# Two attention layers and two MLPs in one launch: three stages in another order, the quantised block turned in fp32, and zero products in TensorE's waits

**Profile.** The page is one execution under the profiler, slowest core; times in us unless marked ns, Lnnn a source line. Parts: engine busy times, 40 slices in busy tenths (PEclk is TensorE's granted clock), DMA queues, the critical chain, the costliest instruction groups (busy, mean ns, idle before and its releaser), DMA issues.

```text
span 230.0 us, 5332 instructions; the slowest of 8 cores (223.4 to 230.0 us)
## 1 busy us (share of the span) xinstructions
PE 203.3 (88%) x2197; PEld 163.7 (71%) x2201; DVE 146.8 (64%) x267; ACT 94.5 (41%) x190; POOL 106.4 (46%) x104
## 2 busy tenths in 40 slices
PE   7697979989999999797979699999787989797994
PEld 2577667757978879485758479998686768693852
DVE  0148968676659596969694347998574276523392
ACT  2163242617163554746555124131295223322372
POOL 4125983956487777765576701874163500000000
PEclk9899888998899999999999999999999999659799
DMA  6599999991135005140000076973000000000001
GB/s 134 165 368 298 349 318 276 317 334 53 23 162 172 14 0 182 34 164 0 3 3 0 1 250 163 351 207 117 0 0 3 0 1 6 3 6 0 0 0 46
DMA packets 6327, 26.02 MB, mean 113 GB/s; under 512 B 752, under 2 KB 2752, under 8 KB 4512
## 3 DMA queue, kind: packets, MB, share of 16 engines
q1 hardware_dynamic: 5312, 23.19, 31.3%
q0 software_dynamic: 704, 2.13, 3.1%
q10 hardware_dynamic: 288, 0.37, 0.6%
HBM read 25.42 MB, written 0.26 MB: 112 GB/s over the span
## 4 chain that ended last, share of the span: by engine, by line
PE 63%; DVE 13%; POOL 9%; issue 7%; ACT 5%; DMA 2%; POOLq 0%; DVEq 0%
PE banks L1015 11%; PE banks L423 10%; PE banks L435 6%; PE banks L526 3%; PE banks L118 3%; PE banks L473 3%; PE banks L556 2%; POOL rstd L345 2%; POOL w_lo L319 2%; PE banks L496 2%; PE banks L1403 2%; PE banks L1360 2%; PE banks L1684 2%; PE banks L1417 2%; POOL es_lo L336 1%
## 5 line engine op out<-in xcount | busy, mean ns | idle before, releaser
L319 POOL TENSOR_TENSOR w_lo<-w_lo_raw,w_hi 128x1024 fp32r<-128x1024 f32 x11 | 26.4, 2402 | 0.1
L633 ACT ACTIVATE w_hi<-w_lo_raw 128x1024 fp32r<-128x1024 f32 x18 | 18.9, 1049 | 1.1 <-DMA w_lo_raw<-in_w_slices 1.1
L118 PE MATMUL banks<-zeros 128*128 128x512 bf16 x57 | 16.6, 435 | 1.6 <-POOL zeros L304 1.3
L998 POOL DMA_INDIRECT we_own<-in_we,expert_rows x8 | 10.6, 1325 | 14.2 <-DMA w1r<-in_w1i 12.1
L526 PE MATMUL banks<-ogT_s,wo 128*128 128x128 f32 x128 | 17.0, 279 | 0.0
L330 POOL TENSOR_TENSOR turned<-turn_x1c,turn_x2s 128x512 f32<-128x512 f32 x7 | 9.1, 1300 | 15.1 <-DVE turn_x2s L757 15.1
L526 PEld LDWEIGHTS banks<-ogT_s,wo 128*128 128x128 f32 x128 | 15.6, 194 | 0.6 <-ACT ogT_s L625 0.5
L435 PE MATMUL banks<-w_lo_raw,hs_f 128*128 128x512 f32 x32 | 16.1, 625 | 0.0
L423 PE MATMUL banks<-hs_f,w_lo_raw 128*128 128x256 f32 x64 | 15.2, 384 | 0.0
L780 DVE RECIPROCAL enz<-banks 128x128 f32<-128x128 f32 x16 | 15.0, 945 | 0.0
L625 ACT ACTIVATE ogT_s<-banks,gn_half 128x512 f32<-128x512 f32 x8 | 5.5, 687 | 20.8 <-PE banks L473 20.8
(11 more groups left out here) (259 smaller groups left out, 602.5 us busy)
## 6 DMA issues: line engine op xcount, KB each, us to landing
w_lo_raw<-in_w_slices SPq DMA_DIRECT2D x12, 1024.0 KB, 8.4
tern_raw<-in_w SPq DMA_DIRECT2D x3, 768.0 KB, 11.1
wo<-in_wo SPq DMA_DIRECT2D x1, 2048.0 KB, 24.5
wo<-in_att_w SPq DMA_DIRECT2D x1, 1536.0 KB
w1r<-in_w1i SPq DMA_DIRECT2D x1, 1408.0 KB, 9.4
w_lo_raw<-in_w_slices SPq DMA_DIRECT2D x2, 512.0 KB, 5.7
w2r<-in_w2i SPq DMA_DIRECT2D x1, 704.0 KB, 4.4
v_s<-in_ws2b SPq DMA_DIRECT2D x1, 384.0 KB, 5.4
```

Of the source, the lines that this page charges most:

```text
L118: pe.matmul(bank, m.zeros[:, 0:P], m.zeros[:, :], start=True, stop=True)
L319: pool.tensor_tensor(low_part(n, 1), raw(n, 1), high(n, 1).bitcast(F32), ALU.subtract).then_inc(w_low_b, 1)
L633: act.activation(high(n, half), raw(n, half), ACT.Copy).then_inc(w_first, 1)
L998: pool.indirect_dma_start(m.we[:, b, :], None, a["we"], bass.IndirectOffsetOnAxis(ap=m.expert_row[:, b:b + 1], axis=0)).then_inc(experts_i ...
```

**Old kernel.**

| | before |
|---|---|
| time, median of 3 runs | 235.67 us (233.58 to 245.8) |
| the profiled execution: its time | 231.82 us |
| its span on the core shown (core 0, the slowest) | 230.0 us |
| spans of the 8 cores | 223.4 to 230.0 us |
| mean granted TensorE clock, by core | 0.938 to 0.988 |
| busy: TensorE, its weight loads, VectorE, ScalarE, GpSimd | 88%, 71%, 64%, 41%, 46% |
| chain of waits: TensorE, VectorE, GpSimd, issue, ScalarE, DMA | 63%, 13%, 9%, 7%, 5%, 2% |
| zero products (`warm`, line 118) | 57 shown, 16.6 us busy |

**Task.**

```python
x = x + attn0(einsum('bct,bcd->bdt', x, w[itok]))      # 16 heads of 128, 64 slots
x = x + ffn0(lora_mlp(x, ada0))                         # below
x = x + attn1(lora_linear(x, ada1))                     # 16 heads of 16, causal softmax
x = x + ffn1(expert_linear(x, expert))                  # below

# attn0
s = clip(hs @ Ws1.T @ Ws2.T + bs2, -32, 32); z = cumlogsumexp(s, 2); es, enz = exp(s), exp(-z)
A = where(tril, (rope(q) @ rope(k).T) * scale, 0)
qv = softmax(enz * (A @ es)); W2 = where(tril, (qv * enz) @ es.T, 0)
o = W2 @ v
y = (rmsnorm(o) * g_norm * silu(g)) @ Wo.T

# lora_mlp: gate, up and down each with base + low rank of the sequence's adapter
h = silu(lora(x, Wg, Ag, Bg)) * lora(x, Wu, Au, Bu); z = lora(h, Wd, Ad, Bd)

# ffn0: ternary weights
tern(w) = clip(round(w / mean(abs(w))), -1, 1) * mean(abs(w))
y = (silu(z @ tern(w1).T) * (z @ tern(w3).T)) @ tern(w2).T

# ffn1: rows quantised to integers of -127..127, and scaled back
q(v) = round(v / s) * s, s = max(max(abs(v)) / 127, 1e-8)
h = silu(gate) * up;  gate, up = split(q(x) @ q(w_gate_up).T)
y = q(h) @ q(w_down).T
```

**Patch.**

- First attention: the slice "low" moves from the end of the order to the place ahead of the "gu" slices, and "b" ahead of the second of them. The last step's products are reordered; its normalisation, turns, copies and output products go by halves, GpSimd waits for the normalisation before its last two low parts, and the third sum over ternary weights comes after it.
- Adapter and ternary MLP: TensorE waits for fewer slices at first; the adapter products and the first ternary gates run on the high part before the low part is there; the gates of the third ternary pair run ahead of all down products; ScalarE and VectorE follow in another order, and ScalarE's row scalings are spread otherwise.
- Last block: the quantised rows are turned ahead of the residual; the tanh and the product after it go by the banks; the hidden block stays in fp32 with `RND` added, is turned in fp32, and `RND` is taken off in the copy that makes it bf16; before, ScalarE took it off first and TensorE turned bf16.
- Zero products: 15, 2, 8, 4 become 20, 2, 6, 1 in the first attention, and 3 and 5 come in there at new places; 0, 1 and 3 before the ternary down products; 4 and 2 in the second attention; 10, 7, 2 in the last block become 1 (new place), 2, 4, 1.

```diff
-WARM_FIRST, WARM_HS, WARM_OG, WARM_Y = 15, 2, 8, 4
+WARM_FIRST, WARM_HS, WARM_OG, WARM_Y = 20, 2, 6, 1
+WARM_K, WARM_V = 3, 5
...
 ORDER = [("qk", 0), ("qk", 1), ("vg", 0), ("qk", 2), ("vg", 1), ("qk", 3), ("vg", 2), ("vg", 3),
-         ("gu", 0), ("gu", 1), ("b", 0), ("wd", 0), ("low", 0)]
+         ("low", 0), ("gu", 0), ("b", 0), ("gu", 1), ("wd", 0)]
 SLICES = len(ORDER)
...
                 rotate(i + 1 + FIRST)
+            if i == LAST:
+                pool.wait_ge(last_og, 2)
             low(LEAD + i)
...
         def turn_og(i):
-            pe.wait_ge(esT_ev, min(i + 2, STEPS))
+            pe.wait_ge(esT_ev, i + 2)
+            pe.wait_ge(o_norm, i + 1)
+            turn(TB, og, HQ, ogT_tr)
+        def turn_last(half):
+            pe.wait_ge(last_og, half + 1)
+            turn((TB, TA)[half], og[:, half * 2 * P:(half + 1) * 2 * P], 2, ogT_tr)
+        def heads_out(i, part=(0, HQ)):
             if i == LAST:
-                pe.wait_ge(last_og, 1)
-            else:
-                pe.wait_ge(o_norm, i + 1)
-            turn(TB, og, HQ, ogT_tr)
-        def heads_out(i, part=(0, HQ)):
-            if part[0] == 0:
+                pe.wait_ge(ogT_ev, i + 1 + part[0] // 2)
+            elif part[0] == 0:
                 pe.wait_ge(ogT_ev, i + 1)
...
         quarter(0, 1, x2_mm)
+        warm(pe, m, OO, WARM_K)
         pe.wait_ge(hs_second, 1)
...
         slots(1)
+        warm(pe, m, OO, WARM_V)
         x1(FIRST)
...
             turn_p(i)
-            if one and i + FIRST >= TURNS:
-                running(i + 1)
             if i >= 2:
...
                 warm(pe, m, OO, WARM_STEP)
+            if one and i + FIRST >= TURNS:
+                running(i + 1)
             slot_weights(i)
+            if i == LAST:
+                heads_out(i - 2, (2, HQ))
+                values(i)
             if i >= 1:
                 turn_og(i - 1)
-            if i >= 2:
+            if 2 <= i < LAST:
                 heads_out(i - 2, (2, HQ))
...
                 scores(i + 1)
-            values(i)
+                values(i)
             if one:
...
         warm(pe, m, AW, WARM_OG)
-        turn_og(LAST)
+        for half in range(2):
+            turn_last(half)
         warm(pe, m, AW, WARM_Y)
-        heads_out(LAST)
+        for half in range(2):
+            heads_out(LAST, (2 * half, 2 * half + 2))
...
             if now:
-                w_high(LEAD + i, 1)
+                if i < LAST:
+                    w_high(LEAD + i, 1)
                 square(i)
...
                 g_t(i + 1)
+        w_high(SLICES - 2, 1)
+        for half in range(2):
+            cols = slice(half * 2 * P, (half + 1) * 2 * P)
+            copy(ogT_s[:, LAST % 2, cols], (TB, TA)[half][:, 0:2 * P], ogT_tr, LAST + 1 + half, ogT_ev, scale=s.gn_half[:, 0:1])
         w_high(SLICES - 1, 1)
-        ogT_out(LAST)
...
             dve.wait_ge(o_gate, STEPS)
-            dve.tensor_tensor(heads(og[:, :]), heads(og[:, :]), s.rstd[:, :].unsqueeze(2).to_broadcast([P, HQ, DK]),
-                              ALU.mult).then_inc(last_og, 1)
+            for half in range(2):
+                x, own = heads(og[:, :])[:, 2 * half:2 * half + 2, :], s.rstd[:, 2 * half:2 * half + 2]
+                dve.tensor_tensor(x, x, own.unsqueeze(2).to_broadcast([P, 2, DK]), ALU.mult).then_inc(last_og, 1)
...
                 w_low(MLP_FROM + i)
-            if LAST - 4 < i < LAST:
+            if LAST - 4 < i < LAST - 1:
                 size(i - LAST + 3)
...
         last_norm()
+        size(2)
     done = Kit()
...
 WARM_X0 = 5
+WARM_F = 0, 1, 3
...
-    ROW_JOBS = [[], row_jobs[0:1], row_jobs[1:2], [], row_jobs[2:6], row_jobs[6:10], row_jobs[10:]]
+    ROW_JOBS = [[], row_jobs[0:1], row_jobs[1:2], [], row_jobs[2:6], row_jobs[6:8], row_jobs[8:10], row_jobs[10:]]
...
+        def f_gates_by_part():
+            for part in range(2):
+                pe.wait_ge((z_first, z_second)[part], 1)
+                for n, (tern, done) in enumerate(((t1, gate_mm), (t3, up_mm))):
+                    for e in range(2):
+                        for c in range(KD):
+                            q = pe.matmul((GB, UB)[n][A_PAIRS % 2][:, e * TOK:(e + 1) * TOK], tern[:, c, e * P:(e + 1) * P],
+                                          zT[part][:, c, :], start=(part == e == c == 0), stop=(part == e == c == 1))
+                    if part == 1:
+                        q.then_inc(done, 1)
         def f_down(k):
-            pe.wait_ge(h_second, k + 1)
             pe.wait_ge(tern_done, 3)
-            for e in range(2):
-                j = 2 * (k - A_PAIRS) + e
-                for c in range(KD):
-                    for part in range(2):
+            for part in range(2):
+                pe.wait_ge((h_first, h_second)[part], k + 1)
+                for e in range(2):
+                    j = 2 * (k - A_PAIRS) + e
+                    for c in range(KD):
                         q = pe.matmul(YB[:, c * TOK:(c + 1) * TOK], t2[:, j, c * P:(c + 1) * P],
                                       hT[part][:, k % 2, e * TOK:(e + 1) * TOK],
-                                      start=(j == 0 and part == 0 and c == 0), stop=(j == HC - 1 and part == 1 and c == KD - 1))
+                                      start=(j == part == c == 0), stop=(j == HC - 1 and part == 1 and c == KD - 1))
             q.then_inc(dn_mm, 1)
-        for done, slices in zip(l0.w_low, (SLICES - ATT_SLICES + 2, SLICES - 2)):
+        for done, slices in zip(l0.w_low, (SLICES - ATT_SLICES, SLICES - 4)):
             pe.wait_ge(done, slices)
...
+        pe.wait_ge(xT_first, 1)
+        for n in range(2):
+            for c in range(KD):
+                for part in range(2):
+                    pe.matmul(AD[:, n * TOK:(n + 1) * TOK], a_w(n, c)[part], xT[0][:, c, :], start=(n == c == part == 0), stop=False)
         pe.wait_ge(xT_second, 1)
...
             for c in range(KD):
-                q = product(AD[:, n * TOK:(n + 1) * TOK], a_w(n, c), chunk(c), c == 0, c == KD - 1)
+                q = pe.matmul(AD[:, n * TOK:(n + 1) * TOK], a_w(n, c)[0], xT[1][:, c, :], start=False, stop=(n == c == 1))
         q.then_inc(u_mm, 1)
...
         gates(1)
+        for done, slices in zip(l0.w_low, (SLICES - ATT_SLICES + 2, SLICES - 2)):
+            pe.wait_ge(done, slices)
         for k in range(A_PAIRS):
...
         q.then_inc(z_mm, 1)
-        pe.wait_ge(z_second, 1)
         pe.wait_ge(tern_done, 2)
-        f_gates(A_PAIRS)
+        pe.wait_ge(h_mul, A_PAIRS - 1)
+        f_gates_by_part()
         f_gates(A_PAIRS + 1)
+        f_gates(A_PAIRS + 2)
         for k in range(A_PAIRS, PAIRS):
+            warm(pe, m, AD, WARM_F[k - A_PAIRS])
             f_down(k)
-            if k + 2 < PAIRS:
-                f_gates(k + 2)
...
-        def pair(k):
+        def th_out(k):
             act.wait_ge(gate_mm, k + 1)
...
+        def scaled_rows(k):
             for n, r in ROW_JOBS[k]:
...
+        def h_high(k):
             act.wait_ge(h_mul, k + 1)
...
         for k in range(A_PAIRS):
-            pair(k)
+            th_out(k)
+            scaled_rows(k)
+            h_high(k)
         act.wait_ge(ad_mask, 1)
...
         act.activation(flat(zT[0]), ZB[:, :], ACT.Copy, scale=0.5).then_inc(z_first, 1)
+        th_out(A_PAIRS)
+        scaled_rows(A_PAIRS)
         for k in range(A_PAIRS, PAIRS):
-            pair(k)
+            h_high(k)
+            if k == A_PAIRS:
+                th_out(k + 1)
+                scaled_rows(k + 1)
+                th_out(k + 2)
+            else:
+                scaled_rows(k + 1)
...
-        def pair(k):
+        def gated(k):
             dve.wait_ge(tanh, k + 1)
+            if k > A_PAIRS:
+                dve.wait_ge(h_mul, k)
             link(m, dve, dve.scalar_tensor_tensor(out=t[:, :], in0=th[:, k % 2, :], scalar=1.0, in1=GB[k % 2][:, :],
...
+        def multiplied(k):
             dve.wait_ge(up_mm, k + 1)
...
+        def h_low(k):
+            dve.wait_ge(h_first, k + 1)
+            dve.tensor_tensor(hT[1][:, k % 2, :], h[:, k % 2, :], hT[0][:, k % 2, :].bitcast(F32),
+                              ALU.subtract).then_inc(h_second, 1)
+        def pair(k):
+            gated(k)
+            multiplied(k)
             if k < A_PAIRS:
...
                     row_scales(0, done)
-            dve.wait_ge(h_first, k + 1)
-            dve.tensor_tensor(hT[1][:, k % 2, :], h[:, k % 2, :], hT[0][:, k % 2, :].bitcast(F32),
-                              ALU.subtract).then_inc(h_second, 1)
+            h_low(k)
...
         for k in range(A_PAIRS, PAIRS):
-            pair(k)
+            gated(k)
+            if k > A_PAIRS:
+                h_low(k - 1)
+            multiplied(k)
+        h_low(PAIRS - 1)
         dve.wait_ge(dn_mm, PAIRS)
...
+WARM_E = 4, 2
...
         pool.tensor_copy(last.hot_t[:, :, :], last.hot[:, :].unsqueeze(2).to_broadcast([last.BR, B, T])).then_inc(set_up, 1)
-        pool.memset(last.hb[:, :, I1:], 0.0).then_inc(set_up, 1)
```

(85 more changed lines are left out.)

**Predicted.** TensorE, busy for 88% of the span, was taken to bound the kernel; gains of 2.5 + 2.5 + 3 + 1 + 1 + 1 = 11 us, plus 1 us for a second low stretch, gave 223.5 us, range 217 to 230.

**Effect.** Change in run time: -3.1%.

The changed kernel takes 227.11 us (median of 4 runs, 226.77 to 230.33) against 234.7 us (4 runs). The ratio is 0.9687, with a 95% interval of 0.9605 to 0.9769: 3.1% faster, 7.3 us. In two later series the kernel before had medians of 232.97 and 232.96 us; against these 227.11 us would be 2.5% less, so part of the 7.3 us may be scatter between series. The ratio and its interval are of undisturbed runs alone, while in the profiled executions of the kernel before and of the one with 18 more zero products the cores of one die were over 1% longer at a lower clock, so stretches are compared there on all cores.

What follows compares the result with a forecast made beforehand.

Steps and rivals of the forecast that it cites:

- End of the first attention: First attention's end: GpSimd waits for VectorE's last normalisation, halves of it taking about 0.8 us together, work pipelined by halves; 2.5 us.
- Ternary block: Ternary block: third pair's gate products move ahead of the first down products, first gates start on the high half; 2.5 us.
- Second attention: Second attention and last block, 196 to 208 us: six zero products fill waits; full clock worth up to 5.1, taken 3.
- turning first: Last block: turning the quantised rows ahead of the residual takes the 0.60 us copy and its turn off the path; 1 us.
- the fp32 turn: Last block: turning the hidden block in fp32 drops a conversion; about 1 us net of the dearer turns.
- the second low stretch: Low clock near 214 us: 1 us added to the sum of 11 us for it.
- Opening: Opening: zero products in the waits and a shorter low clock there give 1 us.
- The strongest way to the other side: Zero products outlast waits, low clock stays or moves denser, GpSimd's delayed low parts hold up next stage; 237 us; slower 0.02.

**Why the prediction was right, and where it was not.**

The time of 227.11 us lies inside the forecast of 223.5 us with 217 to 230 us, and faster by over 2% came true. The main cause of the gain, as far as the profiles show it, is the end of the first attention: from GpSimd's seventh of eight normalisations to the last output product it took 14.3 us before and 9.5 us after, 4.8 of the 5.1 us by which the median core ends earlier. But the forecast was 3.6 us too low, because one large step had the wrong sign, and that the time is in the range owes something to luck: the errors of the first and the third step below cancel in part. Step by step, by the median of the cores:

- **End of the first attention, forecast -2.5 us, measured -4.8 us.** The mechanism was right and the size too small. GpSimd's new wait for the last normalisation is worth 2.0 us: with it taken out of the changed kernel the stretch went from 9.5 to 11.5 us, and VectorE's normalisation from 0.76 to 2.89 us. That the last step's values now run ahead of the turn of the step before, which the forecast didn't name, is worth 0.4 us: with the old order put back the stretch took 9.9 us. The rest, 2.4 us, was not tried alone. The traces put about 0.7 us on the work by halves, and 1.4 us on the clock: before, TensorE waited 1.94 us for the normalised block, and on five of eight cores it then ran at a granted clock of 0.50 for a while (14.3 us, against 12.9 us on the other three). Without a low clock on either side the gain is 3.4 us.
- **Ternary block, forecast -2.5 us, measured -1.2 us.** The third pair's gates did move ahead, but VectorE still does three pairs of gated product, product and low part one after the other, and the chain ends in ScalarE's and GpSimd's row scalings for the next stage, which then starts 0.5 us later. Net 0.7 us.
- **Second attention, forecast -3 us, measured +3.7 us: the step that failed.** The forecast read the low clock on the slowest core (0.50 to 0.62 from 196 to 208 us), took it for the cost and six zero products for the cure. What the low clock cost there was about as forecast: the stretch from the first QK products to the last block's input took 26.1 us on that core and 23.0 to 23.5 us on the four cores of before that had 1.00 throughout, core 7 for one. The six zero products were no cure: without them the stretch of the changed kernel took 26.1 us instead of 27.4 us. What was missed is why TensorE stops there. Its instructions come in blocks: 128 products with their weight loads, which it gets through in 1.6 to 2.9 us, while the next block comes 3.4 to 4.0 us after the one before. The change as a whole moved the end of a block to two products before the end of the second group's values. TensorE stopped there for 2.26 us with every other engine behind it, and during that stop the granted clock fell to 0.50, until 206.6 us on core 7; some low clock stands there on all eight cores. With 18 zero products added to the opening of the old kernel, and nothing else, the same stretch went from 23.9 to 27.5 us; with 16 taken from the opening of the new one it went from 27.4 to 23.8 us, with the clock at 1.00 on all cores. So the growth of that stretch, 3.5 us, comes from the place of the blocks; the 0.5 us ahead of it are the row scalings named above. (The medians of the parts add up to 3.7 us, and not to 4.0 us.)
- **Last block, forecast -1 us for turning first, -1 us for the fp32 turn, -1 us for the second low stretch.** Measured -1.5 us up to the first gate products and -0.8 us after the last: the first two were right in sum, though neither was tried alone. The third is 0 by the median and yet came true where it mattered: three of the eight cores of before, the slowest among them, took 7.1 to 7.2 us for the gates at a clock that fell to 0.50, the other five 5.6 us; after it all take 5.6 us, and so do all cores of the five variants of the changed kernel.
- **Opening, forecast -1 us.** Nothing is shown. To the first products the median core takes 0.5 us more with 20 zero products than with 15, and with 4, 20 and 33 the stretch behind took 61.7, 60.7 and 61.0 us, while five kernels with 20 that are the same up to there scatter from 59.3 to 60.7 us.
- **The adapter products on the high part, not in the sum.** The stretch went from 31.5 to 31.3 us only. VectorE stands there before the last block's weights, whose load starts when the attention ends. On two cores that cost TensorE a wait of 1.9 and 2.1 us and a lower clock behind it (34.2 and 34.4 us for the stretch), and these two are the slowest. With VectorE's row maxima of those weights one pair later all eight cores took 31.5 to 31.7 us, so the two late cores are explained, and the median is not shorter.
- **The strongest way to the other side** was that zero products outlast their waits and the low clock moves to a denser stretch. The second half happened, by another cause, and cost 3.7 of the 237 - 223.5 = 13.5 us that were feared; GpSimd's delayed low parts held up nothing that the trace shows.

One new loss was not explained: on four of eight cores the four steps from the third to the seventh normalisation took 1.3 us more. Each of the four has a stretch at a clock of 0.50 there (at 95 to 102 us on three, 107.6 to 111.0 us on core 7), and the other four have none; with the variants it is 27 of 48 cores, and 0 of 16 in the kernel before and the one with 18 more zero products. The change put the last running sums behind output products there; that this is the cause is not shown.

**What to carry to other kernels.**

Where TensorE is idle with "issue" as the reason, inside a run of equal products, count the products between two such stops: if the count is the same each time, the stops are likely ends of blocks of instructions, and a run of small products (17 columns here) is bound by them. Then every product added or taken anywhere ahead, zero products too, moves the stops; look where they fall after a change, and let a block end behind the products for which other engines wait. And before a clock is taken for a cause, look at it on all cores and at what TensorE did just before it fell.

**What the runs showed of the hardware.**

- A block of TensorE's instructions is 128 products with their weight loads here (102 + 8 + 2 + 16, 120 + 8, 2 + 126, 114 + 8 + 2 + 4), 16 KB each by 17 packets with 0.28 MB. From one stop's end to the next it was 3.45 us (194.19 to 197.64 us, before), 3.8 us (197.91 to 201.74 us, after) and 4.0 us (198.49 to 202.49 us, with 16 fewer zero products in the opening), however little work lay between. TensorE went on 2.2 to 2.9 us after the start of a packet of that queue, and the next packet started 1.0 to 1.6 us after that.
- Moving the stream by 16 to 18 products changed a stretch of 24 us by 3.6 us, in either direction.
- The granted clock fell to 0.50 at 199.8 us on core 7 of the changed kernel, behind a stop of 1.36 us and 1.2 us of small products and 0.3 us into a stop of 2.26 us. It was 0.50 from 141.8 to 145.2 us behind a single wait of 2.14 us at 138.4 to 140.6 us, and it fell behind one of 1.90 us on another core. Behind a wait of 1.94 us at the end of the first attention it fell on 7 of 16 cores of the old kernel, with and without 18 more zero products, so one length of wait did not settle it. It stayed at 1.00 with stops of 0.71, 0.96 and 1.12 us. Its two levels are 1.2 and 2.4 GHz: eight dense products took 2.08 us at the one and 1.05 to 1.16 us at the other. The Trainium skill ("TensorE: Matmul & The Clock Gate", Part 1: The HAM clock gate) names the same two levels. In the profiled execution of before 0.81 was granted as well, on all cores for some time between 23 and 64 us.
- A VectorE product of two SBUF operands, two halves of 128x256, took 0.76 us alone and 2.89 us beside a GpSimd instruction of 2.34 us.
- 2.1 MB of weights issued at once landed so late on some cores that their first use began 11.8 and 12.1 us behind the end of the attention, and 9.7 to 11.0 us on the others, in one and the same execution.
